# Slot weights of the second attention's routing: eight small operations with their own sums in place of three wide ones

## The chip, the cores and the metric

The kernel runs on one core of one Trainium2 chip. The time is the device time of one execution in microseconds (us). Times of single runs are given with their median; the profile is of one more execution, with its own time. The engines are named as in the profile: PE is TensorE's matrix unit (PEld its weight loads), DVE is VectorE, ACT ScalarE, POOL GpSimd, SP SyncE.

## The reference, cut to what matters

The reference is one transformer layer on x of 64 sequences of 64 rows with 256 features (4096 rows in all). Its first half (a small mixture of experts, then attention with relative positions) is added to x. Its second half is an attention with 16 heads, one null key and a causal mask, then a mixture of 64 experts of which every row takes 8, and a shared expert:

```python
scores = sigmoid(xf @ router_w.T)
sfc = scores + correction_bias
...                                  # the best 4 of 8 groups, then the best 8 experts of these: tidx
tw = take_along_axis(scores, tidx, axis=1)
tw = tw / (tw.sum(-1) + 1e-20) * 2.5
combine = zeros((T, E)).at[arange(T)[:, None], tidx].add(tw)
...
routed = sum over experts e of combine[:, e] * (relu(xf @ up_w[e]) ** 2 @ down_w[e])
```

The change concerns the eight values `tw` of a row, and the form in which the kernel lays them beside the row.

## The kernel before, in words

The 4096 rows are 32 tiles of 128 rows, a tile being 128 partitions; four tiles are a block of 512 tokens, so there are 8 blocks. The kernel has three stages: `first_experts`, then `attentions` (first and second attention), then `slot_experts`, which computes the 64 experts over slots. A slot is one (row, expert) pair: each expert's rows lie together in blocks of 128 slots. The second attention therefore ends, for each row, with eight copies of the row, each written by an indirect DMA to its place in `x_slots`; a copy has 258 values, the 256 features, an id and the weight (`stage[:, t, k, D + 1]` is the weight of copy k in tile t).

The second attention (`attention2`) is a pipeline whose order is written out by hand, one program for each engine. A step m of `range(END)` is half a tile of attention; eight steps (`HB`) are a block. In step m DVE does `shift(m + 1)` (L2027 to L2033: adds the bias to the scores, takes the maximum, subtracts it), in odd steps `projected` (L2047 to L2053), then `row_sums(m + 1)` (L2038, L2039), and around these what the routing of earlier blocks has due in that step. ACT takes the exponential (L1793) behind `shift`, POOL multiplies by the reciprocal sums (`normalize`, L1542) behind `row_sums`, PE transposes the result (L1605), multiplies by the values (L1614) and does the scores of two steps later (`scores(m + 2)`, L1588 and L1595), which need the `shift` of the step before to have read the score banks. PE's and ACT's other work (queries L1665, projections L1625, features, the shared expert L1695 and L1719) stands between.

The routing of block r is spread over steps by its age, the number of steps since the attention of block r ended. On DVE: age 2 centres z, the attention's normalized output (`center_z`, L2057 and L2060), ages 3 to 6 make the scores and choose the experts, ages 7 and 8 give each row the eight slots, sorted, in `top8s`. Then `stage_weights` (L2191 to L2201) makes the weights: at age 9 for tile 0, at age 10 for tile 1 (behind `add_shared`, L2128), at age 11 for tiles 2 and 3. `sv[:, t, :]` holds, for each of the 64 experts, the slot of this row, or zero where the expert is not taken; `score[:, r % 2, t, :]` holds the weight of each expert. The weight of copy k is the score at the expert where `sv` equals `top8s[:, t, k]`. Ages 9, 10 and 11 fall into steps 1, 2 and 3 of a block (m % 8). For blocks 0 to 5 these steps also carry attention; blocks 6 and 7 reach them when the attention has ended (the tail). In step 3 `z_features_1` (L2067) stands ahead of the two tiles: it takes from PE the transposed z of the next routed block.

What releases what around it: `stage_weights` waits until the sends of the tile's buffer by the block before have landed (`sent[t]`). Its last operation increments `w_staged`. POOL's `send` (L1548 to L1557) waits for `w_staged` and `z_staged` (ACT's copies of z, L1886) at the first of each tile's eight sends, from age 10 to age 15, some 5 or 6 sends a step, behind that step's `normalize`. ACT's `exp_logits` waits for `w_staged` of the block before, and SP waits for all 32 before it loads the down weights (L1499). `st.done` adds an increment of the step semaphore to an operation, and a wait for it on DVE itself, so the three wide operations follow one another only when the one before has ended:

```python
st.done(dve.tensor_tensor(junk[:], sv[:, t, :].unsqueeze(1).to_broadcast(over_k), ...is_equal))
st.done(dve.tensor_tensor(junk[:], junk[:], score[:, r % 2, t, :]..., ALU.mult))
dve.tensor_reduce(stage[:, t, :, D + 1:D + 2]..., junk[:], AX.X, ALU.add).then_inc(w_staged, 1)
dve.wait_ge(w_staged, n + 1)
```

`junk` has 8 x 64 = 512 columns, so each of the three goes over 512 columns.

Of the kernel before, what the change touches and what calls it, by code (L numbers as in the profile page):

```python
# [12 lines left out]
ALU = mybir.AluOpType  # L13
ACT = mybir.ActivationFunctionType
AX = mybir.AxisListType

P = 128
SEQS, S, D = 64, 64, 256
# [21 lines left out]
E2, M2 = 64, 128  # L40
GROUPS, TOPG, K2 = 8, 4, 8
# [52 lines left out]
def wait(eng, sem, value):  # L94

    if not (isinstance(value, int) and value <= 0):
        eng.wait_ge(sem, value)
# [17 lines left out]
def build(nc, x, xT, condT, cond, bias2, mask, w1gate, w1up, w1down, wtT, wgT,  # L115
# [3 lines left out]
    with ctx:  # L119
# [1180 lines left out]
        def attention2(ph, flat):  # L1300
# [3 lines left out]
            def sb(name, shape, dt=F32):  # L1304
                return ph.enter_context(nc.sbuf_tensor("a2_" + name, shape, dt))

            def sem(name):
                return ctx.enter_context(nc.semaphore("a2_" + name))
# [4 lines left out]
            def piece(n):  # L1313
                nonlocal held
                held += n
                return up_flat[:, held - n:held]
# [12 lines left out]
            k = piece(SPB * KN).rearrange("p (s k) -> p s k", s=SPB)  # L1329
# [4 lines left out]
            def over(shape, first=True):  # L1334
                nonlocal low, high
                n = math.prod(shape)
                if first:
                    low += n
                    assert low <= 4096
                    f = flat[:, low - n:low]  # L1340
                else:
                    high += n
                    assert high <= 8192
                    f = flat[:, high - n:high]
                names = "abcd"[:len(shape)]
                return f.rearrange(f"p ({' '.join(names)}) -> p {' '.join(names)}", **dict(zip(names, shape)))
# [40 lines left out]
            junk = flat[:, picked:low].rearrange("p (k e) -> p k e", k=K2)  # L1387
# [13 lines left out]
            sv = over([TPB, E2])  # L1401
            top8s = sb("top8s", [P, TPB, K2])
# [13 lines left out]
            def part(n):  # L1416
                nonlocal at
                at += n
                return wide[:, at - n:at]
# [5 lines left out]
            score = part(2 * TPB * E2).rearrange("p (w t e) -> p w t e", w=2, t=TPB)  # L1425
            assert at == EARLY * D and WCOLS * D <= K2 * ROW
            stage = part(TPB * K2 * ROW).rearrange("p (t k r) -> p t k r", t=TPB, k=K2)
# [3 lines left out]
            relu_ready, h_ready, sy_done, z_staged, w_staged, tables, tables_out, route_step = (  # L1431
                sem(n) for n in ("relu_ready", "h_ready", "sy_done", "z_staged", "w_staged",
                                 "tables", "tables_out", "route_step"))
# [588 lines left out]
            def vector_program(dve):  # L2022
# [168 lines left out]
                def stage_weights(r, t, st):  # L2191
                    n = r * TPB + t
                    wait(dve, sent[t], r * 16 * K2)
                    over_k = [P, K2, E2]
                    st.done(dve.tensor_tensor(junk[:], sv[:, t, :].unsqueeze(1).to_broadcast(over_k),
                                              top8s[:, t, :].unsqueeze(2).to_broadcast(over_k), ALU.is_equal))
                    st.done(dve.tensor_tensor(junk[:], junk[:], score[:, r % 2, t, :].unsqueeze(1).to_broadcast(over_k),
                                              ALU.mult))
                    dve.tensor_reduce(stage[:, t, :, D + 1:D + 2].rearrange("p k o -> p (k o)"), junk[:], AX.X, ALU.add
                                      ).then_inc(w_staged, 1)  # L2200
                    dve.wait_ge(w_staged, n + 1)  # L2201

                def route_first(r, age, st):
# [7 lines left out]
                def route(r, age, st):  # L2211
                    if age == 3:
                        z_features_1(r)
                    elif age == 4:
                        scores_of(r, st)
                    elif age == 5:
                        choose(r, st)
                    elif age == 6:
                        weigh(r, st)
                    elif age == 7:  # L2220
                        take_ranks(r)
                        slots_of_blocks(r, st)
                    elif age == 8:
                        slots_of_rows(r, st)
                        slot_indices(r)
                    elif age == 9:
                        stage_weights(r, 0, st)
                    elif age == 10:
                        add_shared(r, 0)
                        stage_weights(r, 1, st)  # L2230
                    elif age == 11:
                        stage_weights(r, 2, st)
                        stage_weights(r, 3, st)

                st = Steps(dve, dve_step)
# [426 lines left out]
```

## Time and profile before

| | us |
|---|---|
| median of three timed runs | 1971.9 |
| lowest and highest | 1968.4 and 1982.6 |
| the profiled execution, its own time | 1982.5 |
| its span, first to last instruction | 1980.8 |
| second attention, from the first `shift` to the end of the stage | about 611 to 1320 of the span |
| the slot experts behind it | about 1320 to 1981 |

Every row of a view gives a start in us from the beginning of the span, or a sum over a group. In a timeline row the second number is the duration, "x4" means that four neighbours were merged, and the bracket is the idle time of the engine just before, with what ended it ("issue" where the profile shows nothing that it waited for, "remote" where a semaphore rose and the profile doesn't show by what). A window row gives, after its length, the busy time of each engine with its number of instructions, then the granted share of PE's clock and the DMA share.

### The profile page before, as it was taken

What the parts mean: (1) busy time and instruction counts of PE and PEld (TensorE: products, weight loads), DVE (VectorE), ACT (ScalarE), POOL (GpSimd) and SP (SyncE); (2) the same over time, 40 slices, a digit from 0 to 9 for tenths busy, and PEclk for the clock granted to TensorE, in tenths of its full rate; (3) what the DMA queues carried; (4) which work ended last, traced back from release to release, by engine and by line L of the source; (5) the groups of instructions that cost most, each with busy time, mean ns of one, the idle gap of its engine ahead of it and who ended that gap; (6) DMA issues with size and microseconds to landing.
All of it is one profiled execution on the core that took longest, in us unless ns stands there. A gap on an engine that the chain in (4) does not pass through costs nothing. (4 is left out here: it accounts for less than half of the span.)

```text
span 1980.8 us, 35193 instructions
## 1 busy us (share of the span) xinstructions
PE 1495.5 (76%) x11884; PEld 1184.0 (60%) x11885; DVE 1139.8 (58%) x2699; ACT 757.8 (38%) x1346; POOL 982.6 (50%) x922
## 2 busy tenths in 40 slices
PE   6858885878877998988988977218777777777763
PEld 4647883555555776766756754117667666666662
DVE  6545553898765477767877786403233444454445
ACT  3323332444433554645646544203333333333331
POOL 4654555656641114564464546535555455555553
PEclk9889887989898998999999998659988889888886
DMA  9955343689740001111111116374345566676645
GB/s 299 287 165 149 120 144 110 179 228 314 207 119 23 1 2 47 52 66 49 49 65 47 63 49 254 124 213 142 122 126 162 189 199 201 200 217 197 188 141 173
DMA packets 193523, 281.23 MB, mean 142 GB/s; under 512 B 28515, under 2 KB 160240, under 8 KB 190582
## 3 DMA queue, kind: packets, MB, share of 16 engines
q1 hardware_dynamic: 145446, 155.12, 27.6%
q0 software_dynamic: 34560, 84.30, 12.0%
q10 hardware_dynamic: 13392, 40.11, 6.1%
q8 instruction: 82, 1.34, 0.3%
q14 instruction: 43, 0.35, 0.1%
HBM read 137.66 MB, written 152.25 MB: 146 GB/s over the span
## 5 line engine op out<-in xcount | busy, mean ns | idle before, releaser
L2395 POOL DMA_INDIRECT y_rows<-se_ys,se_yidx x320 | 324.4, 1014 | 326.0 <-issue 291.3
L1555 POOL DMA_INDIRECT x_slots<-wide,a_sidx x256 | 257.3, 1005 | 94.7 <-issue 70.8
L2424 PE MATMUL ps<-wide,se_hT 128*128 x640 | 190.4, 450 | 115.3 <-ACT se_hT L2475 114.4
L2424 PEld LDWEIGHTS ps<-wide,se_hT 128*128 128x128 f32 x640 | 138.4, 228 | 141.0 <-issue 120.4
L1542 POOL TENSOR_TENSOR flat<-flat,a_rs 128x512 f32<-128x512 f32 x64 | 70.0, 1094 | 285.1 <-DVE a_rs L2039 283.2
L2541 DVE SCALAR_TENSOR_TENSOR se_h<-ps,se_h 128x512 f32<-128x512 f32 x80 | 55.3, 692 | 203.4 <-ACT se_h L2479 177.4
L2455 PE MATMUL ps<-w_up,se_xsT 128*128 x1280 | 166.7, 286 | 5.2 <-issue 4.2
L2455 PEld LDWEIGHTS ps<-w_up,se_xsT 128*128 128x128 f32 x1280 | 156.9, 200 | 12.3 <-issue 12.0
L1665 PE MATMUL ps<-w_up 128*128 128x256 f32 x448 | 118.4, 415 | 29.5 <-issue 19.2
L2436 PE MATMUL ps<-ident,se_xs 128*128 128x128 f32 x640 | 93.7, 295 | 60.8 <-DMA se_xs<-x_slots 59.8
L2472 ACT COPY se_xsT<-ps 128x512 f32<-128x512 f32 x80 | 46.9, 587 | 236.5 <-PE ps L2436 113.4
L2436 PEld LDWEIGHTS ps<-ident,se_xs 128*128 128x128 f32 x640 | 85.5, 156 | 72.6 <-issue 62.7
L1625 PE MATMUL ps<-w_up,flat 128*128 128x256 f32 x512 | 119.6, 388 | 5.4 <-ACT flat L1804 3.6
L1665 PEld LDWEIGHTS ps<-w_up 128*128 128x128 f32 x448 | 88.3, 204 | 48.3 <-issue 24.1
L491 POOL DMA_INDIRECT y_rows<-wide,e_tail_i x80 | 79.6, 995 | 70.4 <-DVE wide L946 46.4
L1625 PEld LDWEIGHTS ps<-w_up,flat 128*128 128x128 f32 x512 | 98.6, 195 | 26.7 <-issue 9.2
L2550 DVE TENSOR_SCALAR se_ys<-ps,se_tail 128x256 f32<-128x256 f32 x160 | 69.9, 478 | 73.5 <-PE ps L2424 63.7
L1029 POOL TENSOR_TENSOR flat<-flat,a_mx 128x1024 f32<-128x1024 f32 x32 | 60.8, 1901 | 98.9 <-DVE a_mx L1240 98.9
L2479 ACT ACTIVATE se_h<-ps 128x512 f32<-128x512 f32 x80 | 47.9, 599 | 157.5 <-remote 98.1
L2485 ACT ACTIVATE se_ys<-ps,se_tail 128x256 f32<-128x256 f32 x160 | 66.9, 471 | 50.6 <-PE ps L2424 46.6
L2444 PE MATMUL ps<-ident,se_h 128*128 128x128 f32 x320 | 52.1, 288 | 41.4 <-DVE se_h L2541 41.4
L2530 DVE COPY se_tail<-se_xs 128x8 f32<-128x8 f32 x80 | 14.1, 176 | 119.0 <-remote 60.1
(373 smaller groups left out, 3643.0 us busy)
## 6 DMA issues: line engine op xcount, KB each, us to landing
x_slots<-wide SPq DMA_DIRECT2D x50, 1032.0 KB, 13.6
se_xs<-x_slots SPq DMA_DIRECT2D x80, 516.0 KB
se_got<-y_rows ACTq DMA_DIRECT2D x56, 512.0 KB
wide<-x_slots SPq DMA_DIRECT2D x20, 516.0 KB
e_xr<-in_x SPq DMA_DIRECT2D x16, 512.0 KB
w_up<-in_up SPq DMA_DIRECT2D x8, 1024.0 KB
wide<-in_down SPq DMA_DIRECT2D x5, 1024.0 KB
y_rows<-se_ys,se_yidx POOLq DMA_INDIRECT x320
```

Source lines behind the costliest of these rows:

```text
L491: pool.indirect_dma_start(out=y1_rows[g // GPB], out_offset=bass.IndirectOffsetOnAxis(ap=tail_i[:, g % TR1, b:b + 1], axis=0), in_=ys[g % ...
L1029: pool.tensor_tensor(q, q, mx[:, n % TPB].unsqueeze(2).to_broadcast([P, H1, S]), ALU.subtract).then_inc(s_sh, 1)
L1542: pool.tensor_tensor(pn[:, m % 2].rearrange("p j h k -> p h j k"), sc[:, m % 2, :, :, 0:S], rs[:, m % 2].rearrange("p (h j) -> p h j", h=2 ...
L1555: pool.indirect_dma_start(out=x_slots, out_offset=bass.IndirectOffsetOnAxis(ap=sidx[:, r % 2, t, k_:k_ + 1], axis=0), in_=stage[:, t, k_, ...
L1625: last = pe.matmul(ps[:, 7, 0:D], oT[:, j, :], wo[:, j, :], start=(j == 0), stop=(j == J2 - 1))
L1665: last = pe.matmul(bank[:, a * 2 * P:(a + 1) * 2 * P], wq[:, c, (2 * jj + a) * P:(2 * jj + a + 1) * P], xT_[:, c, u * 2 * P:(u + 1) * 2 * ...
L2395: pool.indirect_dma_start(out=y_rows, out_offset=bass.IndirectOffsetOnAxis(ap=yidx[:, (w - 2) % TR, b:b + 1], axis=0), in_=ys[:, (w - 2) % ...
L2424: last = pe.matmul(y_bank(w, side)[:, (b % 2) * D:(b % 2 + 1) * D], hT[:, b, :], w_dn[:, bass.ds(e[b], 1), :].rearrange("p o n -> p (o n)" ...
L2436: last = pe.transpose(ps[:, b // 2, (b % 2 * C + c) * P:(b % 2 * C + c + 1) * P], xs[:, w % XR, b, c * P:(c + 1) * P], ident[:])
L2455: last = pe.matmul(z_bank[:, b * P:(b + 1) * P], xsT[:, (w - 1) % 2, b, c, :], w_up[:, bass.ds(e[b], 1), c, :].rearrange("p o m -> p (o m) ...
L2485: last = act.activation(ys[:, (w - 2) % TR, b, :], y_bank(w, 0)[:, b * D:(b + 1) * D], ACT.Copy, scale=tail[:, (w - 2) % TR, b, 1:2])
L2550: last = dve.tensor_scalar(ys[:, (w - 2) % TR, b, :], y_bank(w, 1)[:, (b - 2) * D:(b - 1) * D], tail[:, (w - 2) % TR, b, 1:2], None, ALU.mult)
```

## The change

Each weight gets one operation of 64 columns that compares, multiplies and sums: it takes `sv`, compares it with the one value `top8s[:, t, k]` of the row, multiplies by the scores and writes the sum to the weight's place. There are eight for a tile, with no wait between them; the last increments `w_staged`. The wide form needed each intermediate result in `junk`; the small operations write theirs to `junk[:, k, :]`, and nothing reads it.

```diff
                 def stage_weights(r, t, st):
                     n = r * TPB + t
                     wait(dve, sent[t], r * 16 * K2)
-                    over_k = [P, K2, E2]
-                    st.done(dve.tensor_tensor(junk[:], sv[:, t, :].unsqueeze(1).to_broadcast(over_k),
-                                              top8s[:, t, :].unsqueeze(2).to_broadcast(over_k), ALU.is_equal))
-                    st.done(dve.tensor_tensor(junk[:], junk[:], score[:, r % 2, t, :].unsqueeze(1).to_broadcast(over_k),
-                                              ALU.mult))
-                    dve.tensor_reduce(stage[:, t, :, D + 1:D + 2].rearrange("p k o -> p (k o)"), junk[:], AX.X, ALU.add
-                                      ).then_inc(w_staged, 1)
+                    for k in range(K2):
+                        last = dve.scalar_tensor_tensor(junk[:, k, :], sv[:, t, :], top8s[:, t, k:k + 1],
+                                                        score[:, r % 2, t, :], ALU.is_equal, ALU.mult,
+                                                        accum_out=stage[:, t, k, D + 1:D + 2])
+                    last.then_inc(w_staged, 1)
                     dve.wait_ge(w_staged, n + 1)
```

## Rows read from the trace of the kernel before

**Rows 1.** The page, part 1: busy time and share of the span by engine.
```profile
PE 1495.5 (76%) x11884; PEld 1184.0 (60%) x11885; DVE 1139.8 (58%) x2699; ACT 757.8 (38%) x1346; POOL 982.6 (50%) x922
```
**Rows 2.** Windows, one block of 512 tokens: engines' busy time.
```profile
core 0: us, PE busy (x) PEld busy (x) DVE busy (x) ACT busy (x) POOL busy (x), PEclk, DMA share, GB/s
760.30:839.50 79.20, 71.39 (x608) 53.12 (x608) 58.56 (x155) 43.51 (x80) 41.15 (x40) 0.94 0.15 54
```
**Rows 3.** Windows, steps 1, 2 and 3 of a block, same columns.
```profile
742.46:749.31 6.85, 6.05 (x61) 4.80 (x58) 6.58 (x14) 4.54 (x10) 1.38 (x1) 1.00 0.00 1
749.31:757.69 8.38, 8.38 (x76) 6.67 (x75) 7.80 (x15) 7.88 (x12) 2.61 (x3) 1.00 0.01 2
757.69:772.57 14.88, 8.50 (x68) 6.19 (x66) 8.59 (x16) 4.42 (x8) 11.94 (x12) 0.68 0.28 99
```
**Rows 4.** Timeline of DVE, step 3: where tiles 2 and 3 begin.
```profile
768.23 0.68 DVE L2195 TENSOR_TENSOR flat<-flat,a_top8s 128x512 f32<-128x512 f32 x1
...
770.39 0.69 DVE L2195 TENSOR_TENSOR flat<-flat,a_top8s 128x512 f32<-128x512 f32 x1
```
**Rows 5.** Groups of DVE, 600 to 1300: busy us, mean ns | idle before.
```profile
L2199 DVE TENSOR_REDUCE wide<-flat 128x8 f32<-128x512 f32 x32 | 22.0, 688 | 1.1
...
L2060 DVE SCALAR_TENSOR_TENSOR wide<-wide,a_mvb,a_goutb 128x256 f32<-128x256 f32 x32 | 13.4, 480 | 0.3
...
L2184 DVE MAX8 a_top8s<-flat 128x8 f32<-128x64 f32 x32 | 4.9, 213 | 0.3
...
L2117 DVE TENSOR_REDUCE a_stat<-wide 128x4 f32<-128x256 f32 x8 | 3.4, 420 | 0.5 <-DVE wide L2116 0.3
...
L2109 DVE MATCH_VALUE_LOAD flat<-a_top,flat 128x8 f32 x32 | 2.7, 84 | 4.5 <-remote 4.3
```
**Rows 6.** Timeline of DVE: operations that follow one another without a wait.
```profile
751.59 1.67 DVE L2060 SCALAR_TENSOR_TENSOR wide<-wide,a_mvb,a_goutb 128x256 f32<-128x256 f32 x4
...
1185.95 0.08 DVE L2109 MATCH_VALUE_LOAD flat<-a_top,flat 128x8 f32 x1
1186.02 0.21 DVE L2109 MATCH_REPLACE8 flat<-a_top,flat 128x64 f32<-128x64 f32 x1
...
1266.17 0.61 DVE L2184 MAX8 a_top8s<-flat 128x8 f32<-128x64 f32 x4
```
**Rows 7.** Timeline of all engines, steps 2 and 3, around the shift.
```profile
753.61 0.69 DVE L2038 TENSOR_REDUCE a_rs<-flat 128x8 f32<-128x520 f32 x1 [0.34 <-ACT flat L1793]
...
757.69 0.70 DVE L2027 TENSOR_TENSOR flat<-ps,w_up 128x520 f32<-128x520 f32 x1
...
758.88 0.11 PEld L1588 LDWEIGHTS ps<-w_up 2*128 2x128 bf16 x2 [0.39 <-issue]
...
760.77 0.69 DVE L2038 TENSOR_REDUCE a_rs<-flat 128x8 f32<-128x520 f32 x1
...
763.48 1.05 POOL L1542 TENSOR_TENSOR flat<-flat,a_rs 128x512 f32<-128x512 f32 x1
```
**Rows 8.** Timeline, step 3 and behind it: the shift's end and ACT's exponential.
```profile
774.03 0.70 DVE L2033 TENSOR_TENSOR flat<-flat,a_mx 128x520 f32<-128x520 f32 x1
...
776.80 0.64 ACT L1793 ACTIVATE flat<-flat 128x520 f32<-128x520 f32 x1
```
**Rows 9.** Timeline, tail: what follows tile 0 of blocks 6 and 7.
```profile
1211.43 0.18 DVE L2057 RECIPROCAL a_sd<-a_sd 128x4 f32<-128x4 f32 x1
...
1213.35 1.71 ACT L1863 ACTIVATE wide<-wide,a_sd 128x256 f32<-128x256 f32 x4 [1.87 <-DVE wide L2060]
...
1269.32 0.95 POOL L1555 DMA_INDIRECT x_slots<-wide,a_sidx  x1 [16.76 <-DVE wide L2199]
```
**Rows 10.** Waits, 640 to 1320 (us, times, longest); then PE's timeline, step 3.
```profile
DVE flat L2067 <- remote: 30.8, 6, 5.9
...
767.50 3.78 PE L1665 MATMUL ps<-w_up 128*128 128x256 f32 x8 [6.18 <-issue]
```

## Prediction

> **What bounds the kernel now.** I read the page's busy shares first, to see whether VectorE (DVE), the only engine that the change touches, is the bound. It is not: it is busy 58% of the span, TensorE (PE) 76% [rows 1]. Since a share is a mean over stages, I next read the windows of the second attention, one block of 512 tokens at a time. The reader sees 79.2 us a block, PE busy in 71.4 of them and DVE in 58.6 [rows 2]. Then the same view step by step, for the three steps of a block in which slot weights are made (steps 1, 2 and 3 of 8; one row tile, one, and two). Here DVE looks worse: busy 6.58 of 6.85 us and 7.80 of 8.38 us, but 8.59 of 14.88 us in step 3, where every engine but POOL waits for a long while [rows 3]. So a saving on DVE could count only in steps 1 and 2, if DVE sets their end; the timeline says what does.
>
> Eight blocks make slot weights, 4 row tiles each, 32 in all. Six of them (24 tiles) do it while scores and softmax of a later block run; the last two (8 tiles) do it in the tail, when no attention is left to run beside them.
>
> **The price of one row tile.** *Removed:* three operations of 512 columns and the waits between them. Two tiles follow each other in step 3, at 768.23 and 770.39 [rows 4]: 2.16 us a tile, waits included.
>
> *Added:* eight operations of 64 columns with a per-partition scalar, each with its own sum. The trace has no operation of this kind, so I build it. The nearest is the centring of z: the same kind of operation with 256 columns, four without waits in 1.67 us, 0.48 us for one [rows 5, 6]. From start to start that is (1.67 - 0.48) / 3 = 0.397 us. A column costs (688 - 420) / 256 = 1.05 ns, from a 512 and a 256 column sum [rows 5]. Take off 192 columns, 0.201 us: 0.196 us for 64 columns. The sum must also get out. Whether that takes an instruction of its own no row shows; the nearest short instruction tied to a longer one is the value load ahead of a replace: 84 ns by itself, and the replace starts 0.07 us after it [rows 5, 6]. So a pair is 0.196 + 0.07 = 0.266 us, eight are 2.13 us, and the last one adds its drain (0.48 - 0.397 = 0.083) and 0.03 us for the wait: 2.24 us. Against 2.16 us that is **+0.08, say +0.1 us a tile**: as many columns, more fixed costs, fewer waits.
>
> *Bounds.* From below: 64 columns at the pace of the four MAX8, (0.61 - 0.213) / 3 = 0.132 us [rows 5, 6], and a sum that costs nothing: 8 x 0.132 + 0.11 = 1.17 us, -1.0 a tile. From above: every operation runs out before the next starts, 0.48 - 0.201 = 0.28 us and 0.03 to start, and the read runs out too, 0.084 + 0.03: 8 x 0.424 = 3.39 us, +1.2 a tile. If the sum also halves the column rate, 8 x 0.067 = 0.54 more: +1.8. I take +0.1, because the centring of z is the row nearest in kind: unwaited operations on DVE do overlap.
>
> The Trainium skill ("VectorE: DVE Perf Modes", sections "The DRAIN you can't avoid" and "Rules for kernel authors") speaks against this change: chains without semaphores gain nothing, so one should have few operations, not few waits. Here the trace does not agree: four unwaited MAX8 of 213 ns take 0.61 us, not 0.85 [rows 5, 6]. By that rule the tile would be at the upper bound, which the first rival carries.
>
> **What of it lies on a path.** *Steps 1 and 2, six blocks.* After tile 0 DVE shifts scores and centres z, then takes row sums, for which it sits 0.34 us idle until ACT's exponential ends [rows 7]. So tile 0 may grow by 0.34 us for nothing. Tile 1 then stands ahead of the shift at 757.69, whose end at 758.39 lets PE score the step after next. PE starts its weights at 758.88 behind 0.39 us of issue time [rows 7], so it could have begun at 758.49: 0.1 us of room. Row sums 20 come at 760.77, but POOL normalizes them only at 763.48, behind its sends [rows 7]. A faster tile therefore gives nothing: PE takes the scores no sooner, POOL the sums no sooner. A slower one costs (D - 0.34, if above 0) + D - 0.1 for an extra of D a tile, at +0.1 nothing.
>
> *Step 3.* Its two tiles come behind the long gap. The shift that follows ends at 774.73, ACT's exponential takes it at 776.80 [rows 8]. 2.07 us are free, so two tiles at +0.1 are hidden; without that cover they would cost 0.2 us a block.
>
> *Tail.* Two tiles are exposed. In the last but one block, tile 0 stands right ahead of the reciprocal at 1211.43, from which centring, and ACT's scaling with 1.87 us of idle before it, follow. In the last block, the sum of tile 0 ends POOL's wait of 16.76 us for the first of 32 sends [rows 9]. The six others lie beside PE work or POOL's sends. Here an extra counts in full: 2 x 0.1 = 0.2 us.
>
> *Sum.* 6 x 0 + 0.2 = +0.2 us on the profiled execution's 1982.5 us: 1982.7. That execution is 10.6 us above the median of the three timed runs; +0.2 on the median gives **1972.1 us**, that is no change. Within 1% is about what a measurement of this kernel can tell from no change. With the lower bound, -1.0 a tile, the tail gives 2 us and the rest nothing: 1970.
>
> **Rivals.** *1. Small operations run one by one, and it is slower.* At +1.2 a tile, steps 1 and 2 lose 0.86 + 1.1 = 1.96 us, step 3 loses 2.4 - 2.07 = 0.33; six blocks 13.7, tail 2.4: 16 us, 1988 us. With sums at half the column rate, +1.8: 1.46 + 1.7 + 1.53 = 4.69 a block, 28 and 3.6: 32 us, 2004 us. The price is 26 D - 15 us; it passes 1% (20 us) from D = 1.35. For it: an operation that must hand out a sum may have to finish first, and no row shows one. Against: the overlap of [rows 6], and the idle time behind step 2 may swallow part of the loss. The Trainium skill ("Vector Engine (DVE) Microarchitecture Reference", section "7. Points that are easy to get wrong") has the half rate for this operation on two 32-bit SBUF sources, none being left to read the accumulator back. The centring of z has two such sources and runs 256 columns in 0.397 us, less than the 0.54 us of half rate, but it takes no sum [rows 5, 6].
>
> *2. The gap of step 3 moves.* In six blocks DVE waits for PE's transposes of z, 30.8 us together, 5.1 us each, and PE starts the next queries behind 6.18 us of idle [rows 10]. Its releaser is given as remote, so I don't know what ends it. If it hung on the wide operations, which end just before it, half or all of it could go: 1957 or 1941 us. Against: PE falls idle at 767.50 - 6.18 = 761.32, 3.6 us after the last wide operation gave way to the shift at 757.69, and POOL is busy through it, 11.94 of 14.88 us [rows 3, 7, 10]. It could as well grow.
>
> *3. The change does not do what it says*: each small operation still ends in a wait. Then it is rival 1 without the half rate, at most 1988 us.
>
> **How the numbers follow.** Forecast 0.72; rival 1 (with 3) 0.15, of which 0.09 beyond 1%; rival 2 0.13, of which 0.08 faster by over 1%. Scatter of single runs (1968 to 1983) adds 0.03 to either side: faster 0.11, same 0.77, slower 0.12. The range goes down to half the gap, 1957, and up to the first price of rival 1 with a little scatter, 1990.
>
> **What would show it.** Lines of a tile: eight operations of about 0.28 us with starts 0.2 to 0.3 apart, 2.2 to 2.4 us from the first to whatever follows. Starts 0.4 apart or more are rival 1. Block windows still 77 to 82 us with PE at 71; DVE busy within 15 us of 1139.8. The shift behind tile 1 ends as before against PE's weights. If blocks shrink or grow by over 2 us while the tiles cost what I say, the gap moved and rival 2 holds.

## The result, and the profile after

The changed kernel took 1987.2 us (median of 20 runs, 1973.6 to 2000.0), the kernel before beside it 1970.3 us (20 runs, 1950.6 to 1990.5). The ratio is **1.0091, 95% interval 1.0068 to 1.0115**: about 17 us slower. That is less than the 1% that the prediction calls no change, but it is clear of the scatter, since the interval lies above 1. The range held it; the reasons did not all hold.

The tiles became cheaper, not dearer. Timeline of DVE, step 3 of the fourth of the blocks shown below (start, duration, engine, line, operation):

```profile
1008.88 0.69 DVE L2067 COPY flat<-ps 128x512 f32<-128x512 f32 x1 [11.94 <-remote]
1009.49 0.28 DVE L2195 SCALAR_TENSOR_TENSOR flat<-flat,a_top8s,wide 128x64 f32<-128x64 f32 x1
1009.69 0.08 DVE L2195 DVE_READ_ACCUMULATOR flat<-flat,a_top8s,wide 128x1 f32 x1
1009.69 0.28 DVE L2195 SCALAR_TENSOR_TENSOR flat<-flat,a_top8s,wide 128x64 f32<-128x64 f32 x1
...
1011.25 0.28 DVE L2195 SCALAR_TENSOR_TENSOR flat<-flat,a_top8s,wide 128x64 f32<-128x64 f32 x1
...
1013.02 0.70 DVE L2027 TENSOR_TENSOR flat<-ps,w_up 128x520 f32<-128x520 f32 x1
```

One operation starts 0.20 us after the other. Each has a second instruction that reads its sum out, and that starts together with the next operation. The two tiles begin at 1009.49 and 1011.25, the shift at 1013.02: 1.76 us a tile, against 2.16 in [rows 4].

In steps 1 and 2 a tile takes longer in either form, because one of its operations is held up while POOL normalizes. Timeline of DVE, tile 0, first the kernel before (POOL's normalizing from 746.62 to 748.00), then the changed one (from 742.72 to 743.76):

```profile
747.14 1.42 DVE L2197 TENSOR_TENSOR flat<-flat,wide 128x512 f32<-128x512 f32 x1
```

```profile
742.72 1.13 DVE L2195 SCALAR_TENSOR_TENSOR flat<-flat,a_top8s,wide 128x64 f32<-128x64 f32 x1
```

From its first operation to the shift, tile 0 takes 2.85 us before and 2.56 us after, tile 1 takes 2.68 and 2.22 us.

The page's first part, busy time by engine, answers to [rows 1]:

```profile
PE 1489.9 (75%) x11884; PEld 1178.7 (59%) x11885; DVE 1130.7 (57%) x3115; ACT 757.0 (38%) x1346; POOL 974.7 (49%) x922
```

The groups of POOL's sends and of the instruction that reads a sum out (busy us, mean ns, idle before):

```profile
L1555 POOL DMA_INDIRECT x_slots<-wide,a_sidx x256 | 251.5, 983 | 97.3 <-issue 72.4 <-DVE flat L2195 24.6 <-PE ps L1605 0.3
L2195 DVE DVE_READ_ACCUMULATOR flat<-flat,a_top8s,wide 128x1 f32 x256 | 20.3, 79 | 1.5 <-issue 1.5
```

DVE is busy 9 us less, with 416 more instructions. POOL's sends, which the change doesn't touch, are shorter by 22 ns in the mean (983 ns; 1005 ns in the kernel before).

The blocks grew all the same. Windows, five blocks, each from PE's transposes of step 3 to those of the next block; first the kernel before, then the changed one (columns as in [rows 2]):

```profile
757.76:837.36 79.60, 71.79 (x610) 53.48 (x609) 58.96 (x156) 43.91 (x80) 41.53 (x41) 0.94 0.16 55
...
995.39:1077.63 82.24, 72.72 (x611) 53.74 (x609) 58.94 (x156) 43.90 (x80) 41.02 (x41) 0.94 0.15 53
1077.63:1154.12 76.49, 69.10 (x599) 51.22 (x598) 58.84 (x155) 41.81 (x73) 40.84 (x40) 0.96 0.16 56
sum 396.36, PE 356.65 PEld 264.34 DVE 294.66 ACT 217.45 POOL 206.00; mean PE 71.33 PEld 52.87 DVE 58.93 ACT 43.49 POOL 41.20
```

```profile
753.86:833.60 79.74, 71.88 (x610) 52.96 (x609) 57.73 (x208) 43.90 (x80) 40.31 (x41) 0.94 0.15 54
...
993.46:1080.42 86.96, 74.19 (x610) 53.85 (x609) 57.68 (x208) 43.90 (x80) 39.73 (x41) 0.90 0.14 50
1080.42:1162.68 82.26, 70.67 (x599) 51.88 (x598) 58.05 (x208) 41.70 (x73) 40.24 (x41) 0.92 0.15 53
sum 408.82, PE 359.22 PEld 264.45 DVE 288.85 ACT 217.19 POOL 200.84; mean PE 71.84 PEld 52.89 DVE 57.77 ACT 43.44 POOL 40.17
```

That is 12.5 us in five blocks (408.82 - 396.36): next to nothing in the first, 4.7 us in the fourth, 5.8 in the fifth. The whole spans of the two profiled executions differ by 4.0 us only, since what lies ahead of these blocks and behind them came out 3.9 and 4.6 us shorter; so the blocks are where a loss shows, and where the rest of the 17 us lies isn't shown. Steps 1, 2 and 3 of the block of [rows 3], and step 3 of the fourth, show where:

```profile
738.56:745.12 6.56, 5.76 (x60) 4.55 (x57) 6.36 (x26) 4.25 (x9) 1.04 (x1) 1.00 0.00 1
745.12:753.33 8.21, 8.21 (x76) 6.52 (x75) 7.42 (x28) 7.71 (x14) 2.16 (x3) 1.00 0.01 2
753.33:769.61 16.28, 10.02 (x74) 7.12 (x73) 8.00 (x41) 3.90 (x6) 11.59 (x12) 0.69 0.28 98
...
992.92:1013.02 20.10, 11.07 (x77) 7.95 (x76) 7.92 (x42) 5.60 (x10) 11.57 (x12) 0.66 0.22 79
```

Steps 1 and 2 are 0.29 and 0.17 us shorter, as the shorter tiles allow. Step 3 is longer, 16.28 against 14.88 us, and 20.10 us in the fourth block (14.13 in the kernel before, from shift to shift). The waits say for what (us in total, times, longest); this row answers to the first of [rows 10], 30.8 us:

```profile
DVE flat L2067 <- remote: 56.2, 6, 11.9
```

So the gap of step 3 moved, and grew. The timeline of that fourth step 3 shows its shape:

```profile
997.27 0.37 PE L1676 MATMUL ps<-ident,wide 128*128 128x128 f32 x1 [1.16 <-issue]
...
998.00 0.37 PE L1676 MATMUL ps<-ident,wide 128*128 128x128 f32 x1 [0.36 <-issue]
...
998.71 0.37 PE L1676 MATMUL ps<-ident,wide 128*128 128x128 f32 x1 [0.34 <-issue]
...
999.44 1.53 PE L1676 MATMUL ps<-ident,wide 128*128 128x128 f32 x5 [0.36 <-issue]
...
1006.47 0.96 POOL L1555 DMA_INDIRECT x_slots<-wide,a_sidx  x1 [0.30 <-issue]
1006.74 0.58 ACT L1868 COPY flat<-ps 128x512 f32<-128x512 f32 x1 [10.41 <-remote]
1007.38 3.61 PE L1665 MATMUL ps<-w_up 128*128 128x256 f32 x8 [6.40 <-issue]
```

PE's last transposes of z are recorded as ended at 1000.97, yet ACT, which waits for the first half of them alone, starts its copy at 1006.74. All this while POOL sends without a pause other than one normalizing. The queries (L1665), for which PE seems to wait for nothing, begin 0.06 us after that copy's end, so PE's pause is ACT's wait handed back. The transposes themselves are spread out too: the first four begin 0.7 us apart. In step 3 one block ahead of the five, in which nothing is sent yet, all eight take 1.09 us, and the same copy follows at once:

```profile
689.35 1.09 PE L1676 MATMUL ps<-ident,wide 128*128 128x128 f32 x8
...
690.04 0.58 ACT L1868 COPY flat<-ps 128x512 f32<-128x512 f32 x1 [0.43 <-PE ps L1676]
```

What PE is handed while sends follow one another is late, then, in both kernels. The question for the experiments was why it is later with the small operations.

### The profile page after: what moved, and what is told of

Its sections match the earlier page's. It is cut to its first block and busy times, and to the rows that moved or that the text cites. A ratio compares the mean times of both kernels' runs of the same rounds, so it can differ in the third digit from the quotient of the medians.

```text
span 1984.8 us, 35609 instructions
## 1 busy us (share of the span) xinstructions
PE 1489.9 (75%) x11884; PEld 1178.7 (59%) x11885; DVE 1130.7 (57%) x3115; ACT 757.0 (38%) x1346; POOL 974.7 (49%) x922
## 5 line engine op out<-in xcount | busy, mean ns | idle before, releaser
L1555 POOL DMA_INDIRECT x_slots<-wide,a_sidx x256 | 251.5, 983 | 97.3 <-issue 72.4
L1665 PE MATMUL ps<-w_up 128*128 128x256 f32 x448 | 116.2, 409 | 27.3 <-issue 27.1
L1665 PEld LDWEIGHTS ps<-w_up 128*128 128x128 f32 x448 | 87.5, 202 | 46.9 <-issue 33.6
L1695 PE MATMUL ps<-flat,wide 128*128 128x512 f32 x128 | 65.9, 640 | 31.3 <-issue 29.8
```

Source lines behind the costliest of these rows:

```text
L1555: pool.indirect_dma_start(out=x_slots, out_offset=bass.IndirectOffsetOnAxis(ap=sidx[:, r % 2, t, k_:k_ + 1], axis=0), in_=stage[:, t, k_, ...
L1665: last = pe.matmul(bank[:, a * 2 * P:(a + 1) * 2 * P], wq[:, c, (2 * jj + a) * P:(2 * jj + a + 1) * P], xT_[:, c, u * 2 * P:(u + 1) * 2 * ...
```

## The experiments

Each ratio is to the kernel before on the same chip; that took 1933 us on the chip of the first four runs and 1968 us on those of the others. "Wait for z" is the row of L2067 above (sum of six blocks; L2072 in the kernels with a rest).

**Where the loss sits.** Theory *timing*: a shorter tile puts the scores and the sends against each other in another way. Rival *the operation*: sums or more instructions cost by themselves.

```diff
+                    if t < 2:
                         for k in range(K2):
...
+                    else:
+                        over_k = [P, K2, E2]
...
```

The second run has `t >= 2` in its place.

> Small operations for row tiles 0 and 1 of every block, the wide ones for tiles 2 and 3. Tiles 0 and 1 end just before the long gap of step 3, tiles 2 and 3 run behind it. Theory 'timing' (a shorter tile 0 or 1 shifts the scores and the sends against each other, and the gap grows by that): the whole loss is here, ratio to the kernel before 1.006 to 1.011, VectorE's wait for z in step 3 over 45 us in six blocks. Rival 'the operation' (the sums, their read instructions or the number of instructions cost by themselves, wherever they stand): half the loss, 1.003 to 1.006.

Measured 1.0072 (1.0038 to 1.0106), wait for z 43.4 us, a little under the 45 expected.

> The wide operations for tiles 0 and 1, the small ones for tiles 2 and 3. Theory 'timing': tiles 2 and 3 come behind the gap and have slack, so ratio 0.997 to 1.003 and VectorE's wait for z in step 3 near 31 us in six blocks. Rival 'the operation': the other half of the loss, 1.003 to 1.006.

Measured 1.002 (0.998 to 1.006), wait for z 19.7 us, shorter than I had thought. The loss comes with tiles 0 and 1, ahead of the gap, not with the number of small operations.

```diff
+                    for i in range(3):
+                        dve.max(top8[:, i, :], sv[:, i, :])
                     for k in range(K2):
```

> Small operations for all tiles, and ahead of them three MAX8 of 64 columns into a scratch tile, about 0.4 us, so that a tile takes the 2.16 us of before again. Theory 'timing': the loss goes, ratio 0.997 to 1.003, gap near 31 us. Rival 'the operation': the loss stays, 1.007 to 1.011 or a little more.

Measured 1.011 (1.0052 to 1.0168). I took theory *timing* as fallen with that, but the run doesn't show it. Tiles 2 and 3 have the old length again (2.14 us); tile 1 takes 2.22 us as in the changed kernel (752.02 to 754.24), because the three MAX8 fill time that its first small operation otherwise spends beside POOL's normalizing.

```diff
                         last = dve.scalar_tensor_tensor(junk[:, k, :], sv[:, t, :], top8s[:, t, k:k + 1],
-                                                        score[:, r % 2, t, :], ALU.is_equal, ALU.mult,
-                                                        accum_out=stage[:, t, k, D + 1:D + 2])
+                                                        score[:, r % 2, t, :], ALU.is_equal, ALU.mult)
+                    last = dve.memset(stage[:, t, :, D + 1:D + 2], 1.0)
```

> The eight small operations without their sums; one memset of eight columns writes ones in place of the weights, so the sums over experts are left out. Theory 'timing': the tile is still about 0.4 us shorter than before, so the loss stays, ratio 1.006 to 1.011. Rival 'the operation', if it is the sums or the instruction that reads them out: the loss goes, 0.997 to 1.003.

Measured 1.0027 (0.998 to 1.0073): it holds ends of both expectations and decides nothing. (This kernel leaves the sums out; every weight is 1.)

**Which tile, and do the sends matter?** The new theory came from POOL's timeline: in the kernel before, the first send of a block lies beside the wide operations of tile 1 and takes 1.31 us. The sends behind it take 0.96 us.

```profile
755.01 1.19 DVE L2195 TENSOR_TENSOR flat<-flat,a_top8s 128x512 f32<-128x512 f32 x1
755.81 1.31 POOL L1555 DMA_INDIRECT x_slots<-wide,a_sidx  x1 [0.16 <-issue]
...
757.43 0.96 POOL L1555 DMA_INDIRECT x_slots<-wide,a_sidx  x1 [0.30 <-issue]
```

```diff
-                SENT_UP_TO = (0, 6, 12, 17, 22, 27, TPB * K2)
+                SENT_UP_TO = (0, 0, 8, 14, 20, 26, TPB * K2)
```

> The kernel before with the sends of a block spread otherwise: none in step 2, then 8, 6, 6, 6, 6 in steps 3 to 7, so that in step 3 they start only behind the normalizing, after the scores and z transposes of that step. Theory 'sends' (what PE was handed while sends follow each other without a pause is not through until the sends so far have landed): the gap of step 3 goes, VectorE's wait for z in step 3 under 8 us in six blocks, and the time falls, ratio 0.975 to 0.990. Rival (the gap has another cause, or it is one of the profiler alone): ratio 0.995 to 1.005.

Measured 1.0022 (0.9983 to 1.0061): the gap of step 3 is gone, but no time is saved. Waits of that kernel, where L1874 is ACT's sigmoid of the logits, which PE makes in step 4:

```profile
ACT wide L1874 <- remote: 26.7, 6, 4.5
```

The gap hangs on the sends: moved with them, it holds up the logits, which PE does next. I had expected it to vanish and 1 to 2.5% with it.

> The changed kernel with the sends moved in the same way. Theory 'sends': the change costs only through that gap, so this is as fast as the wide form with moved sends or a little faster, ratio to it 0.995 to 1.002. Rival 'the operation' (the small operations cost by themselves): 1.007 to 1.011 times the wide form with moved sends.

Measured 1.0283 (1.0229 to 1.0336), that is 1.026 times the wide form with the same sends, where I had expected no difference. The same row:

```profile
ACT wide L1874 <- remote: 104.6, 7, 36.1
```

The longest stands in the tail; the six others are 10.9 to 13.5 us each, where the wide form has 4.4 to 4.5.

In these two kernels the sends of step 3 lie beside tiles 2 and 3. POOL's timeline there, wide form, then small form:

```profile
752.96 1.31 POOL L1555 DMA_INDIRECT x_slots<-wide,a_sidx  x1 [0.16 <-issue]
754.58 0.96 POOL L1555 DMA_INDIRECT x_slots<-wide,a_sidx  x1 [0.30 <-issue]
755.85 1.24 POOL L1555 DMA_INDIRECT x_slots<-wide,a_sidx  x1 [0.30 <-issue]
757.40 0.96 POOL L1555 DMA_INDIRECT x_slots<-wide,a_sidx  x1 [0.30 <-issue]
758.67 1.35 POOL L1555 DMA_INDIRECT x_slots<-wide,a_sidx  x1 [0.31 <-issue]
```

```profile
753.26 1.05 POOL L1555 DMA_INDIRECT x_slots<-wide,a_sidx  x1 [0.15 <-issue]
754.62 0.96 POOL L1555 DMA_INDIRECT x_slots<-wide,a_sidx  x1 [0.30 <-issue]
755.88 0.96 POOL L1555 DMA_INDIRECT x_slots<-wide,a_sidx  x1 [0.30 <-issue]
757.15 0.96 POOL L1555 DMA_INDIRECT x_slots<-wide,a_sidx  x1 [0.31 <-issue]
758.42 1.02 POOL L1555 DMA_INDIRECT x_slots<-wide,a_sidx  x1 [0.30 <-issue]
```

Wide operations on DVE stretch three of the five sends to 1.24 us and more; the small ones leave them at 0.96 to 1.05. The five blocks take 402.8 us with the wide form and 440.4 us with the small one, by their windows.

> Small operations for row tile 0 alone (step 1, before any send of the block). Theory 'first send' (the wide operations of tile 1 stretch the first send beside them, 1.31 in place of 0.96 us, so the sends stand otherwise to the scores of step 3): no loss here, 0.997 to 1.003, wait for z as with the wide form. Rival (an earlier end of tile 0 or of step 1): the loss is here, 1.006 to 1.010.

Measured 0.9993 (0.9955 to 1.0031), wait for z 30.6 us: nothing.

> Small operations for row tile 1 alone (step 2, beside the block's first send). Theory 'first send': the whole loss of tiles 0 and 1 is here, 1.005 to 1.010, the first send takes 0.96 us and the second starts 0.25 us earlier against PE's transposes. Rival: no loss, 0.997 to 1.003.

Measured 1.0055 (1.0024 to 1.0087), wait for z 50.4 us. POOL's first two sends of a block, tile 0 small, then tile 1 small:

```profile
749.66 1.31 POOL L1555 DMA_INDIRECT x_slots<-wide,a_sidx  x1 [0.16 <-issue]
751.28 0.96 POOL L1555 DMA_INDIRECT x_slots<-wide,a_sidx  x1 [0.30 <-issue]
```

```profile
748.01 1.05 POOL L1555 DMA_INDIRECT x_slots<-wide,a_sidx  x1 [0.16 <-issue]
749.37 0.96 POOL L1555 DMA_INDIRECT x_slots<-wide,a_sidx  x1 [0.30 <-issue]
```

The loss is made by tile 1, the tile beside a send: from the first send to the second it is 1.36 us in place of 1.62. (The first send takes 1.05 us there, not the 0.96 expected.)

**Pace or burst?** Theory *pace*: the denser the sends, the longer PE is held up, and a wide operation beside them thins them out. Rival *burst*: eight short operations without waits hold PE up themselves.

```diff
+                    if t == 1:
+                        st.done(dve.tensor_tensor(junk[:], sv[:, t, :].unsqueeze(1).to_broadcast([P, K2, E2]),
+                                                  top8s[:, t, :].unsqueeze(2).to_broadcast([P, K2, E2]), ALU.is_equal))
                     for k in range(K2):
```

> The changed kernel, and in row tile 1 one wide comparison of 512 columns with its wait ahead of the eight small operations, its result thrown away, so that the first send of a block has a wide operation beside it again. Theory 'pace' (while sends follow each other every 1.26 us PE gets next to nothing through, and a wide VectorE operation that stretches a send gives it room): the first send takes about 1.3 us again, VectorE's wait for z falls from 56 to about 31 us in six blocks, ratio to the kernel before 0.997 to 1.004. Rival 'burst' (eight short operations without waits by themselves hold PE up): the loss stays, 1.005 to 1.010, wait over 45 us.

Measured **0.9934** (0.9901 to 0.9966), wait for z 21.3 us, the first send 1.31 us again. The median of all twelve runs is 1964.4 us against 1967.8, so a gain over the kernel before isn't shown; but an operation whose result is thrown away takes the loss back, and the eight short operations are still there, which speaks against the rival. Tile 1 takes 3.01 us here (757.52 to 760.52), so this run doesn't part a longer send from a longer tile.

```diff
                             in_=stage[:, t, k_, :], in_offset=None).then_inc(sent[t], 16)
+                        if n == 0:
+                            rests[0] += 1
+                            pool.memset(rest[:], 0.0).then_inc(made, 1)
+                            pool.wait_ge(made, rests[0])
```

`rest` is a scratch tile of 256 columns, `rests` counts for the wait. The two runs behind this one have `n % 2 == 1` in place of `n == 0`.

> The changed kernel, and on POOL a memset of 256 columns with a wait behind the first send of each block, so that the second send starts some 0.4 us later, as with the wide form or later. Theory 'pace': ratio 0.997 to 1.004, wait for z near 31 us. Rival 'burst': 1.005 to 1.010, wait over 45 us.

Measured 1.0023 (0.9998 to 1.0049), wait for z 35.3 us. DVE runs as in the changed kernel (tile 1 takes 2.22 us); a rest on POOL alone takes most of the loss away. (The loss is the 1.0091 of the result above; the changed kernel itself wasn't run on this chip.) As far as that goes, neither the eight operations nor the shorter tile makes the loss by itself; it hangs on where POOL's sends stand.

> The changed kernel with the same rest on POOL behind every second send. Theory 'pace': PE gets through between the pairs, wait for z under 25 us in six blocks and the waits of later steps shorter too, ratio 0.980 to 1.000. Rival 'burst': no gain, 1.004 or more.

Measured **0.9878** (0.9853 to 0.9902), wait for z 20.2 us. It is faster than both kernels. POOL's timeline and the windows of the same five blocks:

```profile
749.03 0.96 POOL L1556 DMA_INDIRECT x_slots<-wide,a_sidx  x1 [0.30 <-issue]
749.99 0.33 POOL L1561 MEMSET a_rest<- 128x256 f32 x1
750.60 1.49 POOL L1556 DMA_INDIRECT x_slots<-wide,a_sidx  x1 [0.28 <-issue]
```

```profile
sum 381.99, PE 350.94 PEld 261.38 DVE 293.40 ACT 217.66 POOL 225.17; mean PE 70.19 PEld 52.28 DVE 58.68 ACT 43.53 POOL 45.03
```

Against the changed kernel's profile above (the kernel before takes 1970 us beside that one, 1968 us here), POOL is busy 24 us more in five blocks (225.17 and 200.84), and the blocks are 27 us shorter (381.99 and 408.82). PE is busy 8 us less in them (350.94 and 359.22), in part because the gap also costs clock. Windows of the eight matmuls of queries behind it, the kernel before (the 3.78 us of [rows 10]), then this one, in which PE waits 1.57 us for them:

```profile
767.50:771.30 3.80, 3.80 (x9) 3.08 (x10) 3.54 (x6) 0.00 (x0) 2.90 (x3) 0.50 0.32 109
```

```profile
754.37:756.36 1.99, 1.99 (x9) 1.78 (x10) 1.96 (x18) 0.00 (x0) 1.69 (x3) 1.00 0.23 71
```

After 6.18 us of idle PE works at a granted clock of 0.50, which is 1.2 GHz, after 1.57 us at 1.00, which is 2.4 GHz.

> The kernel before with the rest on POOL behind every second send. Theory 'pace': the form of the weights no longer counts, so this is within 0.4% of the changed kernel with the same rests. Rival 'burst': it is faster than that one by 0.7% or more.

Measured 0.9893 (0.9861 to 0.9926), wait for z 19.1 us. With the rests, wide and small form are within 0.15% of each other, with intervals of about 0.3% either way: these runs show no cost of the change by itself.

## Why the prediction was right or wrong

*The price of a tile was wrong in size and sign.* I had +0.08 us; it is -0.40 (1.76 against 2.16) for tiles 2 and 3, from which I had read the old price. For tiles 0 and 1, which stand beside POOL's normalizing, it is -0.29 and -0.46, and the old price was 2.85 and 2.68. The time of 64 columns was right: 0.196 us worked out, 0.20 from start to start. "As many columns" was wrong: three passes over 512 columns are 1536, eight over 64 are 512. The sum goes by measured times, so it isn't touched. The failed term is the 0.07 us for the sum. The instruction that reads it exists, 79 ns each, but it starts together with the next operation and costs nothing: a pair is 0.206 us ((1.76 - 0.11) / 8) in place of 0.266, 0.48 us a tile. I had taken it from the value load, which does hold the next operation up. The rules of the Trainium skill weighed there don't decide it either. That chains without semaphores gain nothing is not seen here, since 0.28 us operations start 0.20 us apart; the same section of the Trainium skill ("VectorE: DVE Perf Modes", "The DRAIN you can't avoid") says that a next operation that is not held starts earlier, which the prediction left out. The half rate in the Trainium skill ("Vector Engine (DVE) Microarchitecture Reference", "7. Points that are easy to get wrong") isn't seen: by an estimate from it the starts would be 0.26 us apart.

*Rivals 1 and 3 fell* with that: starts are 0.2 us apart, and no wait stands between them.

*"A faster tile therefore gives nothing" was the step that failed.* For steps 1 and 2 I looked at who waits for DVE (PE's scores, POOL's normalizing), and both do stand as I said. I did not look at what runs beside DVE. The first send at 755.81 is in the trace of before with 1.31 us, the others with 0.96, and it lies beside tile 1. Taking the wide operations away made the first send shorter and brought those behind it closer, and PE's results then came later: the wait for z was 50.4 us with tile 1 alone in the small form, 30.6 us with tile 0 alone. The prediction put the effect of a faster tile in steps 1 and 2 at nothing; with all tiles in the small form the blocks grew by 2.5 us each.

*Rival 2 was the right mechanism with the price on one side only.* I priced the gap going (1957, 1941) and left "it could as well grow" without a number or a chance of its own. My reason against it, that PE falls idle 3.6 us after the last wide operation, was no reason: what the wide operation acts on is the send beside it, at once, and the delay builds up behind that. The text's own test, blocks that grow by over 2 us, gave the answer, 12.5 / 5 = 2.5 us a block, though its other half, tiles that cost what I said, was not met.

*What held:* DVE's busy time within 15 us (9 less), tile 0 without effect (0.9993), tiles 2 and 3 hidden in step 3 (1.002), and the result below 1%. The median came out 15 us above the forecast, for a reason that had no chance in it. That the range held it is luck: its upper end, 1990, was the price of slow small operations, and these came out fast.

*The stretched operations.* That a DVE operation with two SBUF inputs contends with a POOL operation that reads SBUF is in the Trainium skill ("SBUF — State Buffer", "Who interferes with whom"). The trace agrees for POOL's normalizing: a small operation beside it took 1.13 us, the others 0.28. For the sends the same section of the Trainium skill says otherwise: in its probe a tensor_tensor did not stall a DMA whose descriptors GpSimd writes. Here a send took 1.31 us beside a wide tensor_tensor and 0.96 without, and the measurement decides. The same section of the Trainium skill says that DMA never contends with a compute engine; no run here shows by which way the sends hold PE up, so none decides that.

*What stays open:* what in PE stands still. Its instructions are recorded as ended 5.8 us and more before their results are taken; whether they have not run, or only their signals are late, the profile doesn't tell. In part PE itself starts late: before its transposes of z it idles for 32.9 us in 45 places with nothing shown that it waits for, in the kernel before for 8.3 us in 7. Nor is it settled that density is what counts. Whatever thinned the first two sends also moved those behind them against PE's transposes, so the two are not parted there; the rests between all pairs and the moved sends speak for density, but don't prove it. And neither explains all: in `i_rest_first` and `l_wide_beside`, on one chip, the sends up to the wait stand within 0.1 us of each other against the first transpose (830.31 and 840.78 in the second block), yet ACT's copy follows it by 7.0 us in the one (837.28) and by 4.9 us in the other (845.66). The wait for z is a sign of the gap, not its price: tiles 2 and 3 in the small form came with 19.7 us, below the 30.8 of before, and no gain in time; on that chip the kernel before takes 1933 us, and there is no trace of it there. Whether the gap is there when nothing is recorded isn't shown either, as every timed run has a span and a granted clock on record.

## What to carry to other kernels

A faster operation can lose through what it ran beside: before a wide DVE operation is replaced, look at which POOL sends are longer than their neighbours, and who gains from their being slow. Where PE or the engine that takes its results falls idle behind a releaser that the profile can't name while POOL sends back to back, try a short rest on POOL between the sends, before anything on DVE. An operation with its own sum is cheap in a row of such: 0.20 us from start to start for 64 columns, with the reading of the sum hidden. Beside POOL's normalizing one of them took 1.13 us, so read a tile's price where it stands, not from one place for all.

## What the runs showed of the hardware that was not expected

While sends of POOL started every 1.26 us, PE's results came late: with the sends moved to step 3, ACT's wait for the logits summed to 68.5 us in the six blocks (104.6 - 36.1, the longest being in the tail) where the sends stood unthinned, 26.7 us where three of the first five were stretched. The sends need not end first: in the kernel before ACT took z at 766.87, with sends begun up to 771.31. A memset of 0.33 us behind every second send, more work on POOL, made the kernel 1.2% faster. And the same number of sends can cost more: 0.26 us less between the first send and the second, with tile 1 in place of tile 0 in the small form, made the wait for z 50.4 in place of 30.6 us. The gap also costs clock: 0.50 for the queries behind 6.18 us of idle, 1.00 behind 1.57 us.
